# Window attention on one core: a new order of the work around the maximum units, and another queue for the maximum rows

**Trace summary.** How to read it: one execution, slowest core, us unless ns; L and a number is a source line. 1 busy time by engine, 2 the same in 40 slices (tenths; PEclk the granted TensorE clock), 3 DMA queues, 4 the chain that set the end, 5 groups by cost and what they waited for, 6 DMA issues and landing times. The chain is left out here.

```text
span 1764.6 us, 23090 instructions
## 1 busy us (share of the span) xinstructions
PE 1400.6 (79%) x8945; PEld 918.1 (52%) x8966; DVE 863.7 (49%) x1319; ACT 681.6 (39%) x780; POOL 205.1 (12%) x178
## 2 busy tenths in 40 slices
PE   3488888888644999999467898999899883788975
PEld 3444444543444888888255566556566431333432
DVE  2455556554252344443315444444543514878873
ACT  1054554435312343433000422422331434787783
POOL 0000001000005222320120100100100001212200
PEclk8699999998855999999777999999999896889887
DMA  6332334421314544551362332342233104000000
GB/s 174 97 83 63 67 76 82 83 46 51 124 48 150 172 146 163 179 186 67 127 140 38 78 73 43 69 75 53 58 54 52 20 1 150 0 25 12 12 24 24
DMA packets 103309, 140.48 MB, mean 80 GB/s; under 512 B 63029, under 2 KB 67941, under 8 KB 99385
## 3 DMA queue, kind: packets, MB, share of 16 engines
q1 hardware_dynamic: 96938, 120.34, 26.3%
q0 software_dynamic: 5760, 18.88, 3.7%
q10 hardware_dynamic: 528, 0.09, 0.0%
HBM read 80.32 MB, written 23.07 MB: 59 GB/s over the span
## 5 line engine op out<-in xcount | busy, mean ns | idle before, releaser
L827 DVE TENSOR_REDUCE w_neg_max<-ps 128x4 f32<-128x1024 f32 x128 | 155.1, 1222 | 106.6 <-PE ps L973 106.4
L375 DVE TENSOR_REDUCE c_neg_max<-ps 128x4 f32<-128x1024 f32 x128 | 155.4, 1223 | 50.6 <-PE ps L509 50.0
L896 ACT ACTIVATE w_probs<-ps 128x1024 f32<-128x1024 f32 (+1 forms) x128 | 112.6, 919 | 87.9 <-PE ps L994 85.5
L447 ACT ACTIVATE c_probs<-ps 128x1024 f32<-128x1024 f32 x128 | 124.7, 1035 | 39.1 <-PE ps L527 39.0
L968 PE MATMUL ps<-w_kT,w_qT 50*128 50x256 f32 x512 | 71.7, 364 | 49.3 <-DVE w_neg_max L827 18.9
L509 PE MATMUL ps<-c_kT,c_qT 48*128 48x256 f32 x512 | 63.7, 338 | 54.9 <-DVE c_neg_max L375 39.1
L509 PEld LDWEIGHTS ps<-c_kT,c_qT 48*128 48x128 f32 x512 | 41.6, 201 | 106.1 <-DVE c_neg_max L375 52.4
L968 PEld LDWEIGHTS ps<-w_kT,w_qT 50*128 50x128 f32 x512 | 45.3, 208 | 81.4 <-issue 35.9
L873 ACT ACTIVATE w_q_hi<-ps 128x512 fp32r<-128x512 f32 x16 | 9.6, 598 | 179.9 <-PE ps L935 179.9
L1939 PE MATMUL ps<-f_w,f_xqT 128*128 128x512 bf16 x246 | 75.8, 460 | 1.5 <-issue 1.2
L538 PE MATMUL ps<-c_probs,c_v_tok 128*32 128x512 f32 x512 | 73.9, 652 | 2.3 <-ACT c_probs L447 2.3
(11 more groups left out here) (285 smaller groups left out, 2855.4 us busy)
## 6 DMA issues: line engine op xcount, KB each, us to landing
m_wgu<-in_m_wgu SPq DMA_DIRECT2D x8, 1408.0 KB, 6.1
y_d<-m_y SPq DMA_DIRECT2D x8, 1280.0 KB, 6.3
c_qT<-c_q_hi SPq DMA_DIRECT2D x64, 128.0 KB, 4.6
c_w_raw<-in_f_w SPq DMA_DIRECT2D x8, 1024.0 KB, 6.8
m_w_raw<-in_f_w SPq DMA_DIRECT2D x8, 1024.0 KB, 6.8
w_qT<-w_q_hi SPq DMA_DIRECT2D x256, 32.0 KB, 2.1
m_wd<-in_m_wd SPq DMA_DIRECT2D x8, 768.0 KB, 6.7
c_ctxT<-in_ctxT SPq DMA_DIRECT2D x8, 512.0 KB, 3.8
```

The costliest lines, as they stand in the source:

```text
L375: nc.vector.tensor_reduce(neg_max[:, t, :, 2 * ip:2 * ip + 2, gi], banks(*j).rearrange("p r (i k) -> p r i k", i=2), AX.X, ALU.max, negate ...
L447: nc.scalar.activation(probs[:, n % RING, :, :], banks(*j), ACT.Exp).then_inc(done[jobs.slot(j)], 1)
L827: nc.vector.tensor_reduce(neg_max[:, :, a, gi, qb:qb + 2], banks(*j)[:, :, 0:2 * COLS].rearrange("p r (e k) -> p r e k", e=2), AX.X, ALU.m ...
L896: nc.scalar.activation(probs[:, n % RING, :, 0:cols], banks(*j)[:, :, 0:cols], ACT.Exp).then_inc(done[jobs.slot(j)], 1)
```

**Old kernel.**

| what | before |
|---|---|
| median of the timed executions | 1773.14 us |
| the profiled execution, its own time / its span | 1766.38 us / 1764.6 us |
| span busy: TensorE, VectorE, ScalarE | 79%, 49%, 39% |
| one round, 1119 to 1176 us: TensorE, VectorE, ScalarE busy | 52.39, 27.22, 16.08 of 57.00 us |
| one round, 1233 to 1290 us: TensorE, VectorE, ScalarE busy | 51.76, 29.45, 17.77 of 57.00 us |
| granted TensorE clock in these two rounds | 1.00 and 0.97 |
| `w_q_lo` DMAs, 1152.49 and 1160.81 us, SyncE's issue | 3.09 us for four, 2.54 us for four |
| `w_max_hi` and `w_max_lo` DMAs, issue to landing (median) | 4.3 and 3.6 us |
| VectorE's reduction of one `p1` unit (L827) | 1222 ns |

**Computes.**

```python
# b = 8 sequences, T = 256 tokens, 32 heads of 16, 8 key heads, window 64
x = layernorm(x)                                  # 512 wide
q = heads(concat([ctx, x], -1) @ Wq, 32)
k = heads(x @ Wk, 8);     v = heads(x @ Wv, 8)
ssm_k = heads(ctx @ Wsk, 8);  ssm_v = heads(ctx @ Wsv, 8)
scores = q @ concat([ssm_k, k]).T / 4 + alibi     # masked outside 0 <= q - k < 64
out = softmax(scores) @ concat([ssm_v, v])
x = x_in + tanh(g) * (merge_heads(out) @ Wo)
```

**Change tried.**

- In the stretch of `s` and `pv` steps 8 `p1` units are laid in instead of 12, one to three other steps; the other eight lie between the steps behind it.
- The second query half (`q` 1) moves from the end of the round to a place ahead of the last two `p1` units and of `xn` (the transposes of x). With that one `xnT` buffer is enough in place of two.
- `mtr` moves behind `xn`, and only `fc` is left between it and the next round.
- The four DMAs of the maximum rows are issued by ScalarE instead of SyncE.
- `pv` steps run four `s` units late instead of two, with six buffers for the exponentials instead of five.

```diff
-    PAIRS_G, UNITS, RING, LAG = GROUPS // 2, 16, 5, 2
+    PAIRS_G, UNITS, RING, LAG = GROUPS // 2, 16, 6, 4
...
-    xnT = [sb(f"w_xnT{i}", [P, KT, SEQ]) for i in range(2)]
+    xnT = sb("w_xnT", [P, KT, SEQ])
...
-    order = steps("gather", [0], 3) + merge(units(range(UNITS)) + steps("pv", [UNITS // 2 - 1], 0), maxima[:12]) \
-        + norm[:1] + steps("q", [0], 2) + maxima[12:13] + norm[1:2] + outs[:1] + maxima[13:14] + outs[1:] + norm[2:] \
-        + maxima[14:] + steps("kv", [0], 2) + steps("mtr", [0], 1) + steps("otr2", [0], 0) + steps("xn", [0], 3) \
-        + steps("fc", [0], 0) + steps("q", [1], 2)
+    order = steps("gather", [0], 3) + merge(units(range(UNITS)) + steps("pv", range(UNITS // 2 - 2, UNITS // 2), 0), maxima[:8]) \
+        + norm[:1] + steps("q", [0], 2) + maxima[8:9] + norm[1:2] + outs[:1] + maxima[9:10] + outs[1:] + norm[2:] \
+        + maxima[10:11] + steps("kv", [0], 2) + maxima[11:12] + steps("otr2", [0], 0) + maxima[12:14] + steps("q", [1], 2) \
+        + maxima[14:] + steps("xn", [0], 3) + steps("mtr", [0], 1) + steps("fc", [0], 0)
...
-                if what == "mtr":
-
-                    def spread(part, top):
-                        for rt in range(2):
-                            row = 64 * rt + top
-                            sp.dma_start(qT[par][row:row + 1, :, :, :, :].bitcast(F32).rearrange("p a g b n -> p (a g b) n"),
-                                         part[:, rt * P:rt * P + P].bitcast(F32)).then_inc(max_spread, 16)
-
-                    sp.wait_ge(max_hi_done, b + 1)
-                    spread(max_hi, TOP)
-                    sp.wait_ge(max_lo_done, b + 1)
-                    spread(max_lo, TOP + 1)
...
                     nc.scalar.activation(max_hi[:, :], banks(*j)[0:P // 4, 0, 0:2 * P], ACT.Copy).then_inc(max_hi_done, 1)
+                    def spread(part, top):
+                        for rt in range(2):
+                            row = 64 * rt + top
+                            act.dma_start(qT[par][row:row + 1, :, :, :, :].bitcast(F32).rearrange("p a g b n -> p (a g b) n"),
+                                         part[:, rt * P:rt * P + P].bitcast(F32)).then_inc(max_spread, 16)
+
+                    act.wait_ge(max_hi_done, b + 1)
+                    spread(max_hi, TOP)
+                    act.wait_ge(max_lo_done, b + 1)
+                    spread(max_lo, TOP + 1)
```

More of the change, by code:

```diff
@@ L864, in step @@
                     act.wait_ge(full[jobs.slot(j)], jobs.before(b, j) + 1)
-                    nc.scalar.activation(xnT[par][:, :, :].rearrange("p k (t q) -> p t k q", t=BT),
+                    nc.scalar.activation(xnT[:, :, :].rearrange("p k (t q) -> p t k q", t=BT),
                                          banks(*j).rearrange("p t (k q) -> p t k q", k=KT), ACT.Copy).then_inc(done[jobs.slot(j)], 1)
@@ L933, in step @@
                         for k in range(QK):
-                            rhs = ctxT[:, k, :] if k < KT else xnT[par][:, k - KT, :]
+                            rhs = ctxT[:, k, :] if k < KT else xnT[:, k - KT, :]
                             op = nc.tensor.matmul(banks("q", n)[:, 0, e * SEQ:e * SEQ + SEQ], wq[:, k, 2 * n + e, :],
@@ L943, in step @@
                         for k in range(KT):
-                            for i, lhs in enumerate((ctxT, xnT[par])):
+                            for i, lhs in enumerate((ctxT, xnT)):
                                 nc.tensor.matmul(banks("kv", n)[i * KBLK:i * KBLK + KBLK, 1, kb * P:kb * P + P],
@@ L947, in step @@
                                                  start=(k == 0), stop=(k == KT - 1))
-                    for i, rhs in enumerate((ctxT, xnT[par])):
+                    for i, rhs in enumerate((ctxT, xnT)):
                         for k in range(KT):
```

**Estimate beforehand.** TensorE was taken to bound the window attention, busy about 52 of 57 us a round. Gains less new waits, 5.3 - 2.3 = 3.0 us, give 21 us over seven rounds, plus 1 to 2: 1773 - 22 = 1751 us, range 1738 to 1767.

**Outcome.** Run time went down by 0.89%.

The changed kernel takes 1751.47 us (median of 8 executions, 1746.26 to 1755.80), the kernel before, timed beside it again, 1767.25 us (8 executions). The ratio is 0.9911, with a 95% interval of 0.9882 to 0.9940: 15.8 us less by the medians.

A forecast was written before the change was run, and what follows sets the result against it.

The forecast's parts named there:

- TensorE bounds the layer and only its own waits count: Window attention: TensorE busy about 52 of 57 us a round; the change can only take from its 5 us idle.
- Four waits go, worth 5.3 us a round: TensorE's waits for query DMAs, reductions and two slots, halved from two rounds: 1.9 + 1.6 + 0.9 + 1.0 us.
- the two slot waits: TensorE's waits in two rounds: 1.7 us for the second query half's slot, 1.9 us before x transposes for the keys' slot.
- New waits of 2.3 us a round: 1.4 us at the transpose of the maxima, 0.6 us on slots behind the keys, perhaps 0.3 us at the first score unit.
- The maximum rows arrive in time on ScalarE's queue, and would stall on SyncE's: Rows arrive near 7 us after the transpose, first score unit waits perhaps 0.3 us; SyncE's queue, nine us after, would stall.
- Seven rounds gain alike, and 1 to 2 us in the last: Seven rounds with both maxima and scores gain 21 us; later value products give 1 to 2 us in the last round.
- The even order pays: Some 3 us of other products between two maximum units, longer than the 1.2 us reduction, should remove waits for reductions.
- The clock: TensorE in the window attention was taken to run at the full granted clock.
- strongest way to the other side: Maximum rows compete with the second query half's 24 DMAs, land 5 us later, stall every round's start: about 1785 us.

**Why the forecast of 1751 us held, and which of its terms did not.**

Rounds are counted from 0, the first with scores, to 7; the stretch of a round is its part with the score units, up to the first query product, and the rest is what follows.

The main cause of the gain of 15.8 us (1767.25 to 1751.47 us, ratio 0.9911) is that TensorE no longer waits among the score units for the DMAs with the low parts of the second query half. In rounds 1 to 5 before, it waited 9.2 us for them, 1.4 to 2.3 us a round, and had a slower clock behind the longer waits; after, it doesn't wait for them at all.

Two parts of the change each remove this wait. One is the half's earlier place at the round's end, with the transpose of the maxima put behind it. With that move, the maximum rows on ScalarE's queue, and the order of the maximum units and the lag of the kernel before (12 units between the score units; value products two units behind), the kernel took 1740.63 us, ratio 0.9867 (0.9825 to 0.9909), and rounds 1 to 5 took 306.7 us instead of 323.9. The other is the even order, 8 maximum units between the score units and 8 behind. With it, that transpose's place and that queue, but the half left at the round's end, the kernel took 1754.88 us, ratio 0.9951 (0.9928 to 0.9975), and these rounds 320.9 us. Both together with the same lag took 1758.75 us, ratio 0.9964 (0.9937 to 0.9992), and 314.5 us.

So in rounds 1 to 5 the move gains with either order, 17.2 and 6.4 us, and the even order gains 3.0 us only where the half is late. Beside the even order the move doesn't show in the whole time (1758.75 against 1754.88 us): ahead of round 0 the layer took 105.3 us with it and 98.8 without, as much as the rounds gave. The queue by itself is no part of the gain (with it alone the kernel took 1784.14 us, ratio 1.0101), but the new order needs it (with the rows back on SyncE's queue, 1844.64 us, ratio 1.0457). What the transpose's new place gives by itself was not run.

- **TensorE bounds the layer and only its own waits count.** Right. Its busy time stayed (1400.6 and 1402.0 us). But a round was taken to be 57 us, the width of the windows read; in rounds 1 to 5 it was 63.0 to 67.0 us from one first score unit to the next (and not 57 to 58), with 5.8 to 6.5 us idle.
- **Four waits go, worth 5.3 us a round.** Partly (half of the waits read is 5.2). Between 1100 and 1230 us, two rounds, the wait for the query DMAs went from 3.7 to 0 us; that for the reductions of maximum units only from 3.1 to 1.0, and the two slot waits (1.7 and 1.9) came back in other places as 0.8 and 0.7.
- **New waits of 2.3 us a round.** Too few. The one ahead of the transpose of the maxima was put at 1.4 us and measured 1.36, and those for slots behind the keys were put at 0.6 and measured 0.75. Not foreseen were 0.8 us for the slot that the output step still holds and 0.35 ahead of the keys' products. By the wait lists of these 130 us the gains are (3.7 + 2.1 + 1.7 + 1.9 + 0.5 + 0.3) / 2 = 5.1 us a round, the 0.5 for a slot held by `w_o_tok` and the 0.3 for an exponential, and the losses are (2.7 + 1.7 + 0.8 + 0.7 + 0.7 + 0.4 + 0.1) / 2 = 3.55, the 0.4 for exponentials and the 0.1 ahead of the transposes of the outputs. That leaves 1.55 us where 3.0 was forecast; rounds 1 to 5 measured 323.9 - 316.1 = 7.8 us, 1.6 each. This term was the failed one: 3.55 us instead of 2.3.
- **The maximum rows arrive in time on ScalarE's queue, and would stall on SyncE's.** Right in both. No first score unit waited for them in rounds 1 to 7, and with the rows back on SyncE's queue the kernel took 1844.64 us with 8 to 15 us of wait a round. What was missed is that ScalarE's queue isn't free: in the kernel before, with that queue alone, the four issues hold up ScalarE's copies and the kernel took 1784.14 us, ratio 1.0101. It is harmless in the new order, since no PSUM copy of ScalarE stands between the issue and the next round's first exponential.
- **Seven rounds gain alike, and 1 to 2 us in the last.** Wrong. Round 0 lost 0.7 us, round 6 gained 7.7, and the last 0.6, so half of the layer's 16.1 us lies in round 6. That gain came with the move alone (43.3 us instead of 51.4) and with the even order alone (44.5), and for the most part not with the queue alone (49.8). In round 6 before, the DMA wait, the slower clock behind it and three waits at its end came together; its idle time went from 10.2 to 5.5 us.
- **The even order pays.** Not beside the moved half. Both remove the same DMA wait. Over rounds 1 to 5, with the half moved and a lag of two, it took 16.2 us off the stretch (120.8 to 104.6) and put 24.0 on the rest (185.9 to 209.9). Those are 20 units, which cost 0.8 us each between score units and 1.2 behind them. The likely reason, argued and not tested, is that eight units stand there instead of four, a reduction takes VectorE 1.22 us, and the transpose needs the last. With a lag of four the even order changed these rounds by 1.9 us only (316.1 against 314.2).
- **The clock.** The forecast took TensorE to be at the full granted clock, though one of the two windows read had 0.97, and counted a wait as its length. Where the wait for the query DMAs was over 2 us, TensorE went on at a lower granted clock (0.88 or 0.94 over the stretch in three of rounds 1 to 4): the stretch became 1.8 to 3.5 us longer than with a wait of 1.4 us, more than the 0.7 to 0.9 us by which the wait was longer. All stretches after have 1.00 in rounds 1 to 5. In return the output product took 8.8 and 8.7 instead of 7.1 us in two of rounds 1 to 5, at granted clocks of 0.81 and 0.80, behind new waits of 1.36 and 2.76 us ahead of the transpose of the maxima. The Trainium skill, "TensorE: Matmul & The Clock Gate", section "Part 1: The HAM clock gate", names two states of the clock, 1.2 and 2.4 GHz; that the same pair of products took 0.89 us behind the wait and 0.58 us ahead of it, within one stretch before, agrees with a switch between them.

The forecast time was met to half a microsecond, partly by luck: it started from 1773.14 us, and the median of eight executions was 1767.25, so a change of 22 us was forecast and 15.8 were measured. Of the 21 us forecast for seven rounds 14.8 came in the traces, and 7.7 of these in round 6, for reasons that the forecast didn't have. Its strongest way to the other side, maximum rows landing 5 us late beside the query DMAs, did not happen. That the wait of 0.39 us for a reduction, when taken away, gives back less than 0.39 us is plausible from these sums and was not measured by itself.

**What to carry to other kernels.**

When several parts of a reordering remove the same wait, run them one at a time: here one part alone gave 1.3%, and all together 0.9%. Their intervals overlap, but with the same lag the second part clearly cost (ratios 0.9867 and 0.9964). Work moved out of one stretch must be priced where it lands, unit by unit, with the engine that reads its results. And a DMA moved to a computing engine's queue costs that engine its issue time plus the wait ahead of it, so put it where nothing behind it on that engine is urgent.

**What the runs showed of the hardware.**

- SyncE needed 15.3 us to issue the 24 DMAs of one query half, 0.64 us each, though one lands in 2.1 us. Four urgent DMAs behind them made the kernel slower than the one before by 79 us (1844.64 against 1765.26 us).
- Four DMAs issued by ScalarE held it for 3.78 us in the kernel before with that queue, from the copy that feeds them to its next copy.
- In the kernel before, TensorE's granted clock fell behind single waits of 2.0 to 2.3 us among the score units, and not behind those of 1.4 us. With ScalarE's queue alone it fell in the stretches with waits of 2.01 and 1.88 us (0.89 and 0.94) and stayed at 1.00 in those with 1.90, 1.83 and 1.69 us. Shorter waits were followed by a lower clock too: 1.36 us ahead of the transpose of the maxima in one round of the changed kernel (output product 8.81 us at 0.81) and not in three others, and 1.24 or 1.25 us there in three rounds with the even order alone (8.6 to 8.7 us at 0.82). So the length of the wait alone doesn't decide it.
